# Heads walked batch by batch, the work behind a finished batch done within the next one's slots, seven expert buffers

**Profiler page.** How to read it: one execution, slowest core, us unless ns; L and a number is a source line. 1 busy time by engine, 2 the same in 40 slices (tenths; PEclk the granted TensorE clock), 3 DMA queues, 4 the chain that set the end, 5 groups by cost and what they waited for, 6 DMA issues and landing times.

```text
span 1046.7 us, 15987 instructions
## 1 busy us (share of the span) xinstructions
PE 963.1 (92%) x5260; PEld 790.4 (76%) x5260; DVE 770.6 (74%) x1543; ACT 672.4 (64%) x1294; POOL 585.8 (56%) x282
## 2 busy tenths in 40 slices
PE   3899999999999999999999999999999988889930
PEld 2688888888888888888888888888888867656520
DVE  4787877787777777777877787778778757863256
ACT  2577777777777777777777777777777656323313
POOL 4376656665666566656665666566656520255624
PEclk9899999999999999999999999999999998999975
DMA  6036100000000000000000000000000007228977
GB/s 220 1 128 245 31 1 11 0 30 0 10 0 30 0 11 0 30 0 10 0 30 0 10 0 30 0 10 0 0 0 0 1 1 248 82 56 252 255 194 240
DMA packets 28125, 56.70 MB, mean 54 GB/s; under 512 B 4417, under 2 KB 18753, under 8 KB 27201
## 3 DMA queue, kind: packets, MB, share of 16 engines
q1 hardware_dynamic: 25024, 51.89, 14.8%
q0 software_dynamic: 3072, 4.46, 2.2%
HBM read 41.13 MB, written 15.20 MB: 54 GB/s over the span
## 4 chain that ended last, share of the span: by engine, by line
PE 81%; DVE 8%; DMA 5%; ACT 2%; issue 2%; POOL 1%; SPq 0%; ACTq 0%; POOLq 0%; DVEq 0%
PE ps_o L425 17%; PE ps_qk L353 17%; PE ps_s L403 16%; PE ps_t L414 11%; PE ps_vy L392 8%; PE ps_vy L370 8%; DMA sums<-ey,add_row 4%; PE ps_qk L578 1%; DMA acc<-in_xT 1%; PE ps_t L638 1%; POOL xg L1355 1%; DVE left L1116 1%; DVE qk_cos L913 1%; DVE routed L1248 1%; ACT x L767 0%
## 5 line engine op out<-in xcount | busy, mean ns | idle before, releaser
L1276 POOL TENSOR_TENSOR qk_rot<-qk_rot,rope 128x1024 f32<-128x1024 f32 x62 | 155.4, 2507 | 192.1 <-ACT qk_rot L713 192.1
L688 ACT ACTIVATE prob<-ps_s,neg_max 128x512 f32<-128x512 f32 x256 | 177.1, 692 | 71.3 <-DVE neg_max L887 71.2
L1272 POOL TENSOR_TENSOR qk_lo<-qk_rot,qk_hi 128x1024 fp32r<-128x1024 f32 x62 | 148.9, 2401 | 83.4 <-DVE qk_hi L918 83.4
L704 ACT CAST pT_hi<-ps_t 128x512 fp32r<-128x512 f32 x256 | 151.2, 591 | 46.1 <-PE ps_o L425 30.2
L900 DVE TENSOR_TENSOR pT_lo<-ps_t,pT_hi 128x512 fp32r<-128x512 f32 x256 | 170.5, 684 | 10.3 <-ACT pT_hi L704 3.6
L887 DVE TENSOR_REDUCE neg_max<-ps_s 128x1 f32<-128x512 f32 x256 | 174.7, 683 | 0.5 <-PE ps_s L403 0.5
L1278 POOL TENSOR_TENSOR qk_rot<-qk_rot,qk_cos 128x1024 f32<-128x1024 f32 x62 | 157.4, 2539 | 4.9
L414 PE MATMUL ps_t<-consts,prob 128*128 128x128 f32 x1024 | 154.1, 273 | 5.3 <-issue 2.5
L414 PEld LDWEIGHTS ps_t<-consts,prob 128*128 128x128 f32 x1024 | 125.3, 140 | 33.7 <-issue 5.6
L353 PE MATMUL ps_qk<-x_hi,wqk_lo 128*128 128x512 f32 x256 | 103.1, 403 | 14.7 <-DVE x_lo L900 11.2
L403 PE MATMUL ps_s<-qk_hi,qk_lo 128*128 128x512 f32 x256 | 111.9, 437 | 5.0 <-DVE qk_lo L900 3.8
(11 more groups left out here) (203 smaller groups left out, 2085.5 us busy)
## 6 DMA issues: line engine op xcount, KB each, us to landing
sums<-x SPq DMA_DIRECT2D x6, 1408.0 KB, 13.8
wgu<-in_wgu SPq DMA_DIRECT2D x12, 704.0 KB
wd<-in_wd SPq DMA_DIRECT2D x16, 352.0 KB
wqk_raw<-in_wqk SPq DMA_DIRECT2D x8, 512.0 KB, 3.3
passed<-sums SPq DMA_DIRECT2D x16, 256.0 KB, 5.1
routed<-sums SPq DMA_DIRECT2D x16, 256.0 KB, 5.8
acc<-in_wgu SPq DMA_DIRECT2D x4, 704.0 KB
acc<-in_xT SPq DMA_DIRECT2D x4, 512.0 KB, 11.1
```

The source lines that it names most:

```text
L688: nc.scalar.activation(prob[n % 2][:, i, :], ps_s[i % 2][:], ACT.Exp, bias=neg_max[:, n % 2, i:i + 1], accum_out=row_sum[:, n % 2, i:i + 1 ...
L704: nc.scalar.copy(pT[j % 2][0][:], ps_t[j % 2][:]).then_inc(pT_hi, 1)
L1272: return nc.gpsimd.tensor_tensor(out, whole, hi.bitcast(F32), ALU.subtract)
L1276: nc.gpsimd.tensor_tensor(qk_rot[:], qk_rot[:], rope[:, 1], ALU.mult).then_inc(qk_sined, 1)
```

**Old kernel.**

| what | value |
|---|---|
| time, median of 3 runs | 1048.89 us (1048.68 to 1051.5) |
| profiled execution | 1048.54 us, span 1046.7 us |
| PE busy | 963.1 us (92%) |
| DVE busy | 770.6 us (74%) |
| ACT busy | 672.4 us (64%) |
| POOL busy | 585.8 us (56%) |
| granted TensorE clock, mean | 0.968 |

**Task.**

```python
x  = layernorm(x + attention(x, w_qkv, w_out))           # LN1
logits = x @ gate_w.T                                    # 32 experts in 8 groups of 4
keep the 3 groups with the largest maxima, the other logits are set to 0
probs = softmax(logits); topk_w, topk_idx = top_k(probs, 6); topk_w *= 16
each expert takes its first 48 tokens in the order of the tokens
y  = sum over picked experts of topk_w * (silu(x Wg) * (x Wu)) Wd     # expert width 176
y += (silu(x Sg) * (x Su)) Sd                            # shared expert, width 352
out = layernorm(x + y)
```

**Modification.** The batches become the outer walk: 16 heads of one batch, then the next. Weights are loaded and split again for every pair of every batch, and all these splits go to ScalarE (high part) and GpSimd (low part); VectorE keeps none and gives its two normalisations per slot to ScalarE. The hardware loops are gone. x and its sum hold two batches, and a batch's x is loaded and split while the one before runs. Behind each of the first three batches, LN1, the transposes, gate products, routing and the running list of each expert's first 48 tokens are done in portions within slots of the next batch (`r` is the slot's number in its batch); the inverse root is computed on VectorE in 14 operations in place of ScalarE's square root. x1 and the routing weights are stored by batch. The last batch's share is done after attention, between the products of the shared expert, whose first eight products move from VectorE to ScalarE and GpSimd. Seven expert buffers take the place of six, and the staging buffers of the sums become two in place of four.

```diff
-PER_PAIR = 2 * B
+PER_BATCH = 2 * PAIRS
-QUARTERS = TILES // QT
+ROOT_GUESS = float(0x5F3759DF)
-STAGES = 4
+STAGES = 2
-RING = 6
-RING_EARLY = 4
+RING = 7
-NORM_STEPS = [range(1), range(1, COUPLES + 4)]
-X_SPLITS = {0: 1, 2: 2}
-LAST = (PAIRS - 1) * PER_PAIR
+SUM, TURN, LOGITS, TOP_K, KEYS = 3, 7, 9, 10, 13
+        x1T_before = pair_of("x1T", [P, DC, T - S])
+        x1T_raw = sb("x1T_raw", [P, DC, 2 * P])
+        acc = sb("acc", [P, 2, DC, S])
+        x = pair_of("x", [P, 2, DC, S])
+        x1T_last = pair_of("x1T_last", [P, DC, S])
...
+            for g in range(2, B * PAIRS + 2):
+                if g < B * PAIRS:
+                    sp.wait_ge(wqk_lo, 2 * g)
+                    sp.dma_start(wqk_raw[:], wqk_in[g % PAIRS]).then_inc(wqk_in_s, 16)
+                    sp.wait_ge(wv_lo, g)
+                    sp.dma_start(wv_raw[:], wv_in[g % PAIRS]).then_inc(wv_in_s, 16)
+                if g > 2:
+                    sp.wait_ge(wo_lo, 2 * (g - 2))
+                    sp.dma_start(wo_raw[:], wo_in[(g - 2) % PAIRS]).then_inc(wo_in_s, 16)
+                if 3 <= g < 3 + CLEARINGS:
+                    sp.wait_ge(zeroed, 1)
+                    r = (g - 3) * ZERO_ROWS * P
+                    sp.dma_start(sums[r:r + ZERO_ROWS * P, :].rearrange("(p a) d -> p (a d)", a=ZERO_ROWS),
+                                 x1[:, 0:ZERO_ROWS, :].rearrange("p a d -> p (a d)")).then_inc(cleared, 16)
+                b, p = g // PAIRS, g % PAIRS
+                if p == 5 and 1 <= b < B - 1:
+                    load_x(b + 1)
+                if p == 0 and 1 < b < B:
+                    keep_x1(b - 2)
+                if p == 2 and 1 < b < B:
+                    keep_weight(b - 2)
+
+            keep_x1(B - 2)
+            keep_weight(B - 2)
             sp.wait_ge(y_added, HEADS)
             def load_experts(n):
                 sp.dma_start(wgu[n % RING][:], wgu_in[n]).then_inc(w_loaded[n % RING], 16)
                 sp.dma_start(wd[n % RING][:], wd_in[n]).then_inc(w_loaded[n % RING], 16)

-            for n in range(RING_EARLY):
+            for n in range(2):
                 load_experts(n)
-
-            rows = table.rearrange("(t p) w -> p t w", p=P)
-            sp.wait_ge(x1_done, COUPLES)
-            sp.dma_start(rows[:, :, 0:D], x1[:]).then_inc(x1_tabled, 16)
-            for n in range(RING_EARLY, RING):
+            keep_x1(B - 1)
+            for n in range(2, RING):
                 load_experts(n)
-            sp.wait_ge(weighted, 1)
...
+            def behind_start(s):
+
+                b, r = behind(s)
+                if b < 0:
+                    return
+                if r in (SUM, SUM + 1, TURN, TURN + 1, LOGITS, KEYS):
+                    pe.wait_ge(v_lo, s + 1)
+                if r in (SUM, SUM + 1):
+                    turn_sum(b, r - SUM)
+                if r in (TURN, TURN + 1):
+                    turn_x1(b, r - TURN)
+                if r == LOGITS:
+                    project_logits(b)
+                if r == KEYS:
+                    turn_keys(b)
+
...
+            def slot(s):
+                scoring, projecting, mixing = there(s), there(s + 2), there(s - 1)
+                if scoring:
+                    score(s, 0)
+                if projecting:
+                    project_qk(s + 2, 0)
+                if there(s - 2):
+                    mix(s - 2, 3)
+                if s < HEADS:
+                    behind_start(s)
+                if mixing:
+                    turn(s - 1, 0)
+                if scoring:
+                    score(s, 1)
+                if projecting:
+                    project_qk(s + 2, 1)
+                if mixing:
+                    turn(s - 1, 1)
+                if scoring:
+                    score(s, 2)
+                if s < HEADS:
+                    behind_end(s)
+                if there(s - 3):
+                    project_y(s - 3)
+                if mixing:
+                    turn(s - 1, 2)
+                    mix(s - 1, 0)
+                if scoring:
+                    score(s, 3)
+                if mixing:
+                    mix(s - 1, 1)
+                if there(s + 1):
+                    project_v(s + 1)
+                if mixing:
+                    turn(s - 1, 3)
+                    mix(s - 1, 2)
...
+            for j in range(2):
+                turn_sum(B - 1, j)
+            shared_up(0, 0)
+            shared_up(0, 1)
+            for j in range(2):
+                pe.wait_ge(x1_raw, 2 * B)
+                turn_x1(B - 1, j)
+            shared_up(0, 2, (0,))
+            project_logits(B - 1)
+            shared_up(0, 2, (1,))
             shared_up(1, 0)
-            turn_keys()
+            shared_up(1, 1, (0,))
+            pe.wait_ge(logits_kept, B)
+            turn_keys(B - 1)
+            shared_up(1, 1, (1,))
             shared_down(0, 0)
             shared_down(0, 1)
-            shared_up(1, 1)
             shared_up(1, 2)
-            collect_lists()
             shared_up(2, 0)
+            pe.wait_ge(keys_kept, B)
+            spread_chosen()
+            shared_up(2, 1)
             shared_down(1, 0)
-            spread_chosen()
             shared_down(1, 1)
-            shared_up(2, 1)
...
+            def split_wqk(n):
+
+                act.wait_ge(wqk_in_s, 16 * (n // 2 + 1))
+                act.wait_ge(qk_proj, n - 1)
+                nc.scalar.copy(of_head(wqk[0], n % 2), of_head(wqk_raw, n % 2)).then_inc(wqk_hi, 1)
...
+            def behind_work(s):
+                b, r = behind(s)
+                if b < 0:
+                    return
+                if r in (SUM, SUM + 1):
+                    keep_sum(b, r - SUM)
+                if r == TURN - 1:
+                    norm_x1(b, 0)
+                if r == TURN:
+                    norm_x1(b, 1)
+                if r in (TURN, TURN + 1):
+                    keep_x1T(b, r - TURN)
+                if r == LOGITS:
+                    keep_logits(b)
+                if r == KEYS:
+                    keep_keys(b)
+                if r == TOP_K + 2:
+                    softmax_exp(b)
+
+            def slot(s):
+                scoring, mixing, projecting = there(s), there(s - 1), there(s + 2)
                 if mixing:
-                    normalise(base, s - 1, 3)
+                    normalise(s - 1, 3)
+                if there(s - 2):
+                    split_o(s - 2)
                 if scoring:
-                    exp(base, s, 0)
-                if there(base, s - 2):
-                    split_o(base, s - 2)
+                    exp(s, 0)
                 if mixing:
-                    split_pT(base, s - 1, 0)
+                    split_pT(s - 1, 0)
+                if there(s + 3):
+                    split_wqk(s + 3)
                 if scoring:
-                    exp(base, s, 1)
+                    normalise(s, 0)
+                if there(s - 2):
+                    split_wo(s - 2)
+                if s < HEADS:
+                    behind_work(s)
+                if s % 2 and there(s + 1):
+                    split_wv(s + 1)
                 if mixing:
-                    split_pT(base, s - 1, 1)
+                    split_pT(s - 1, 1)
+                if scoring:
+                    exp(s, 1)
                 if projecting:
-                    swap_qk(base, s + 2, 0)
-                    swap_qk(base, s + 2, 1)
+                    swap_qk(s + 2, 0)
                 if mixing:
-                    split_pT(base, s - 1, 2)
+                    split_pT(s - 1, 2)
+                if projecting:
+                    swap_qk(s + 2, 1)
                 if scoring:
-                    exp(base, s, 2)
-                if there(base, v_head):
-                    split_v(base, v_head, v_half)
+                    exp(s, 2)
+                if there(s + 1):
...
+            def invert_root(root, variance, y):
+
+                mark(nc.vector.tensor_scalar(root, variance, EPS, None, ALU.add))
+                settled()
+                mark(nc.vector.tensor_scalar(y.bitcast(I32), root.bitcast(I32), -0.5, ROOT_GUESS, ALU.mult, ALU.add))
+                settled()
+                for _ in range(3):
+                    mark(nc.vector.tensor_tensor(squared[:], y, y, ALU.mult))
+                    settled()
+                    mark(nc.vector.tensor_tensor(squared[:], squared[:], root, ALU.mult))
+                    settled()
+                    mark(nc.vector.tensor_scalar(squared[:], squared[:], -0.5, 1.5, ALU.mult, ALU.add))
+                    settled()
+                    mark(nc.vector.tensor_tensor(y, y, squared[:], ALU.mult))
+                    settled()
...
+            def list_round(b, i):
+                if i == 0:
+                    dve.wait_ge(keys_kept, b + 1)
+                settled()
+                source = left[(i - 1) % 2]
+                highest = chosen[b % 2][:, i * TOP:(i + 1) * TOP]
+                if i == CAP // TOP - 1:
```

(270 more changed lines are left out.)

845 lines of the change are left out of this document (374 added, 471 removed).

**Forecast.** TensorE was taken as the bound while the heads run; 1048.9 us minus 29 gained, plus 12 of TensorE work and 11 of stalls, gave 1043 us. Range 1022 to 1067 us in eight cases of ten; slower 0.38.

**After the run.** Slower: a run takes 8.7% more time than it did.

The changed kernel takes 1141.76 us (median of 4 runs, 1136.94 to 1143.17) against 1049.61 us before: a ratio of 1.0867, 95% interval 1.0831 to 1.0904, or 92 us slower. The profiled execution took 1143.17 us, its span 1141.4 us.

What follows compares the result with a forecast made beforehand.

Steps and rivals of the forecast that it cites:

- the 11 us that the sum put down for stalls: In attention's slots: ScalarE overflowing where norm or x work comes on top, and VectorE's inverse-root chain overflowing one slot; 11 us.
- TensorE's own added work: Three batches' transposes and gate products move onto TensorE's full stretch, about 4 us per batch, 12 us.
- The tail: Last addition of attention to first gather, 61.5 us: only the last batch's share stays, estimated 40 us, so 22 us gained.
- The way to the other side: ScalarE, in order and almost full, delays every slot's first transpose: 0.3 us in 60 slots, 18 us more, near 1061 us.
- The start: First slots no longer wait for the splits of the other batches' x; estimated gain 4 us.
- The seventh expert buffer: With earlier stores of x1 it relieves the transfers beside the scatters, 8.23 us each before; estimated gain 3 us.

**Why the prediction was wrong.**

I forecast 1043 us as the likeliest time, 6 us faster, and measured 1141.76 us, 92 us slower.

**The main cause.** LN1's inverse root, the routing and the token lists of a finished batch are small VectorE operations, most of them with all inputs in SBUF, and the change puts them into slots in which GpSimd works on SBUF operands most of the time (in an ordinary slot 9.8 of 12.95 us). An operation with two inputs in SBUF then stands until the running GpSimd operation ends: 128x128 ones take up to 2.4 us in place of 0.29 us, and the standing adds up to 67.9 us. The low part of the transposed probabilities stands behind these operations in VectorE's queue and comes late, and TensorE, which had stood only 2.5 us in the same slots before, stands for 51.6 us and runs at the lower clock for 63.1 us. With GpSimd's three large operations per slot cut to a few columns and VectorE's work whole, the kernel took 1066.25 us (one run): 75.5 of the 92 us come back, 71.1 of them in these slots. With the same GpSimd work in shorter pieces it took 1104.37 us.

The Trainium skill (SBUF — State Buffer, section "SBUF: two separate sides") says that VectorE and GpSimd share one pair of SBUF ports as an exclusive lock: whichever starts first, a GpSimd operation or a VectorE operation in a 2-port mode or with two SBUF inputs (the latter only against a GpSimd operation that reads SBUF), holds it for its whole instruction. The trace agrees where GpSimd starts first: VectorE's two held operations of slot 12 of the third batch end 0.14 and 0.15 us behind GpSimd's, and a four-column product takes up to 2.2 us beside a whole rotation and 0.66 us beside pieces of a quarter of its length. It also agrees that the maxima of the lists, with one SBUF input, take 723 ns whether GpSimd's large operations are there or not.

**The step that failed** is the 11 us that the sum put down for stalls. The forecast looked for them in an overflow of ScalarE and in one slot with VectorE's inverse root; VectorE's portions of routing and lists got no term, and that GpSimd's work could lengthen any of them was not considered. In the 47 slots from the 17th to the 63rd, TensorE stood 49 us more than before (51.6 - 2.5) and lost about 31.5 us to the clock (half of 63.1 us at 1.2 GHz, an estimate; its busy time is 32.6 us longer than for the same matmuls in the kernel with the short GpSimd operations). So the term came to some 80 us. With the short GpSimd operations it is 10.6 us (13.1 - 2.5) and nothing for the clock. That this is near 11 us is luck: there, too, TensorE waited mostly for VectorE's low part of the probabilities (8.6 us) and for ScalarE's normalisations only 2.4 us.

**What held.** TensorE's own added work was put at 12 us; at the full clock, with the short GpSimd operations, TensorE is busy for 619.5 us in the 47 slots, 14.1 us more than before the change (605.4). The tail was put at 22 us shorter; it is 18.1 us shorter (60.8 us to 42.7 us from attention to the first gather).

**The way to the other side** that I named, ScalarE delaying every slot by 0.3 us, did not happen: from the 11th to the 16th slot, which have no portions, a slot takes 12.91 to 12.95 us, with ScalarE busy for 23.2 us of two slots' 25.9, and with 52 of the 86 us of weight splits taken off ScalarE the kernel took 1140.53 us, 1.2 us less in one run. The direction was on that side, the mechanism was another.

**Small steps that missed.** The start gained 1 us by the 17th slot where I put 4. From the 64th slot to the last addition of attention, which got no term, it takes 9.2 us more, and 7.9 us more with the short GpSimd operations, so most of this is not the standing; the chain of waits has 5.4 us of list work of the third batch on VectorE there, and the granted clock is 0.76 in place of 0.93, but which of them costs what was not tried. The seventh expert buffer was to give 3 us; gathers and scatters take 6.5 us more than before (99.1 us), and 98.6 us with six buffers and four staging buffers, so the buffers are not the reason. The 8.23 us that I read for each scatter is one of six in that chain of waits, which take 4.7 to 9.9 us. The first scatter now comes 21.5 us after the first gather in place of 17.1, with GpSimd's new products of the shared expert in between; that this is the cause was not tried. Without the standing the change would still be slower: with the short GpSimd operations the span is 17.7 us over that before (1064.4 against 1046.7), as attention ends 30.8 us later there, the tail is shorter by 17.9 us, and the experts and the end take 4.8 us more.

**What to carry to other kernels.**

Before small VectorE work is moved under other work, look at what GpSimd does there, and at where the inputs of the moved work lie. In this kernel an operation with two SBUF inputs was priced by the GpSimd operation that it met and not by its own size, and a chain of linked ones met one piece after another, while operations with one input in PSUM, and maxima with one input, kept their time. Compare durations of the same operation in the profile, since the standing is booked as busy. A wait of the engine without slack can cost more than its length: here 49 us of standing came with about 31.5 us lost at 1.2 GHz, and the 13.1 us that stayed with the short GpSimd operations came with none.
